# Moving the first graph layer's weights from GpSimd to VectorE, with a new placement of all stages

## The chip, the cores and the metric

The kernel runs on one core of one Trainium2 chip. Its engines (TensorE, VectorE, ScalarE, GpSimd, and the sync engine that issues the transfers) each work through their own instructions in order and wait for each other by semaphores. The metric is the time of the whole kernel on the device in microseconds; less is better.

## What is computed

Eight graphs (batch 8) of 1024 nodes with 128 features share one symmetric adjacency matrix. A two-layer graph attention net, then a four-head attention masked by the same links, each with a residual and a layer norm:

```python
def _gat(inp, adj_mask, W, a):
    h = jnp.matmul(inp, W)
    f1 = jnp.matmul(h, a[:F_, 0])
    f2 = jnp.matmul(h, a[F_:, 0])
    e = jax.nn.leaky_relu(f1[:, :, None] + f2[:, None, :], ALPHA)
    if adj_mask is not None:
        e = jnp.where(adj_mask[None, :, :] > 0, e, NEG_INF)
    att = jax.nn.softmax(e, axis=2)
    return jax.nn.elu(jnp.einsum('bij,bjf->bif', att, h))
...
out = relu(x @ mlp1_w + mlp1_b); residual = out
out = elu(_gat(relu(out), None, W_fc, a_fc)) + residual        # 256 features, no mask
out = relu(out @ mlp2_w + mlp2_b); residual = out
out = relu(elu(_gat(relu(out), adj, W_hand, a_hand)) + residual)
...
x = layernorm(x + L0(x, adj))
x = layernorm(x + L1(x, adj))     # L1: q, k, v; softmax(q k^T / sqrt(32)) masked by adj; 4 heads; output matrix
```

All of it is computed in the kernel; the arrays are f32.

## The kernel before

Everything of one batch fits in the on-chip memory, so the kernel loads x once a batch and stores the result once. The work is a hand-made software pipeline. Time is cut into **slots**, `for at in SLOTS` on each engine, 32 of them (UNITS = 8 row tiles x 4 heads) for each batch. All engines walk the same slots, each with its own `slot(at)` function; what a slot holds is looked up by `placed(stage, at)` and `through(layer, b, at)` in the table PLANS, which has one plan each for the first, second, last but one and last batch and one for all others. A number r of batch b stands for slot 32 b + r. Within a slot the order is that of the lines of the engine's `slot`; there is no other scheduling. An engine never overtakes itself, so whatever stands behind a waiting instruction waits too.

The first graph layer (slots -3 to 31 of a batch): `turn_x`, `first_mlp`, `first_h`, then the rank-one structure of leaky_relu is used. Up to factors that cancel in the softmax, the weight of node j for node i is max(r_i u_j, v_j). `factors` makes r (rrep, one value per column), `powers` makes u and v (uv), and `gat0_weights(b, k)` makes one 128x512 piece of the weight matrix pw: sixteen a batch, k = 0 to 7 for the first half of the columns, 8 to 15 for the second. Each waits, at the start of a half, for the second layer of the batch before to be through with its part of pw (f_att2). `att1` on TensorE then makes 64 products a batch, each two instructions (f32), eight for one row tile; "att1" in the plan gives its first slot and how many products each slot takes. The products of the first row tile of each half wait for each weight in turn (s_p1). `gat0_row` divides (reciprocal on VectorE, two activations on ScalarE), `elu_parts` and `gat0_elu` (GpSimd) apply the activation, `turn_z`, `second_mlp` and `second_h` lead on to the second graph layer.

The second layer (slots 31 to 51) reuses pw: `over` on ScalarE, `masked` on VectorE, 64 products `att2`, `gat1_rows`, then `gat1_min`, `elu_masked`, `elu_added`, `residual1`, `variance`, `power1` (GpSimd), `deviation1`, `norm1` (GpSimd), `turn_x1`, queries, keys and values. SP's queue stacks the halves of q and k by transfers.

The attention (`FIRST_UNIT` = 58 slots after the batch's slot 0, so beside the graph layers of the next two batches): in each slot `scores` of one unit (TensorE, into the one pair of banks pscore), `row_max` (VectorE; "max_late" says in which slots it comes last instead of early), `exponentials` (ScalarE, for the sums). Seventeen slots later the same scores once more, turned, with the row's maximum folded in: `turned_scores` into pturn, ScalarE's `turned_exponentials`, and every second slot `products` with the values. The link mask of turned scores has two ways. For the units in "mask_by_dve" VectorE takes a minimum of the scores and minusT (`mask_by_vector`, L1318) and ScalarE reads its result; for all others TensorE adds minusT by two further fp8 products (L621) and ScalarE reads the bank itself.

At the start (batch 0) VectorE also makes the masks (`links`, after each first-layer row), and TensorE and ScalarE turn and keep them in slot 25 (`turn_links`, `keep_links`). GpSimd's `slot` holds: power1, norm1, gat0_elu, gat0_weights, power2, biased. VectorE's `slot` holds, in this order: fold, mask_by_vector, f2_top, gat0_row (and links), row_max if early, gat1_rows, residual1's second part, top2, masked, top1, rows1, residual0, min, the first part of residual1, variance, deviation1, low halves of q and k, values, and the last steps of the attention, row_max if late.

Of the kernel before, what the change touches and what calls it, by code (L numbers as in the profile page):

```python
# [1492 lines left out]
```

## Time and profile before

| | us |
|---|---|
| median of 2 runs | 1293.62 (1292.66 to 1294.57) |
| the profiled execution, whole | 1292.02 |
| its span, first to last instruction | 1290.2 |
| TensorE products listed as busy | 1103.9 |
| VectorE | 897.0 |
| ScalarE | 872.4 |
| GpSimd | 423.0 |

The profile is of one execution. Busy shares are averages over stages with different limits, and the ends of TensorE's products are modelled, so that a row's mean duration is longer than the distance at which such products follow each other. Steady periods of one batch each follow one another between about 190 and 1000 us; before lies the start, in which only graph layers run, and behind it the end, in which only the attention of the last batches does.

### The profile page before, as it was taken

To read this page: it belongs to the slowest core of one execution; us is meant where nothing else is said; L and a number is where in the kernel's file an instruction comes from. 1 tells how busy PE (TensorE), PEld (TensorE's weight loads), DVE (VectorE), ACT (ScalarE), POOL (GpSimd) and SP (SyncE) were. 2 spreads that over 40 slices of the span, in tenths; PEclk is the share of its full clock that TensorE was granted. 3 is DMA by queue.
4 is the path that set the end of the run, shared out by engine and by line. 5 is a ranking of instruction groups with operands and counts; after the bars stand their busy time and mean duration, and the time that the engine had idled before them with its cause. 6 is when DMAs were issued, how large, how long until landed. Compare 5 with 4: busy or idle time off the path is not lost. (4 is left out here: it accounts for less than half of the span.)

```text
span 1290.2 us, 17303 instructions
## 1 busy us (share of the span) xinstructions
PE 1103.9 (86%) x6002; PEld 659.5 (51%) x6002; DVE 897.0 (70%) x2054; ACT 872.4 (68%) x1368; POOL 423.0 (33%) x262
## 2 busy tenths in 40 slices
PE   5778877899899999999898989898998887777774
PEld 3556754755466546655565546654665444221221
DVE  0445337877878687877877787778786778786654
ACT  3176148678976898688976897688858876644333
POOL 6910940680057202740085005710364000300000
PEclk9789889999999999999999999999999979799898
DMA  6000020003000200021000300030002000100000
GB/s 205 1 17 1 1 64 18 1 1 83 1 10 9 66 17 9 1 50 42 1 10 9 82 1 10 9 83 1 10 1 58 17 9 2 39 20 9 9 0 17
DMA packets 38037, 32.04 MB, mean 25 GB/s; under 512 B 3968, under 2 KB 30784, under 8 KB 37952
## 3 DMA queue, kind: packets, MB, share of 16 engines
q1 hardware_dynamic: 37952, 30.95, 8.7%
q8 instruction: 48, 0.79, 0.3%
q14 instruction: 37, 0.30, 0.1%
HBM read 13.96 MB, written 4.19 MB: 14 GB/s over the span
## 5 line engine op out<-in xcount | busy, mean ns | idle before, releaser
L1287 DVE CUSTOM_DVE_ANT_0 sm<-pscore,mask 128x1024 f32<-128x1024 f32 x256 | 312.2, 1220 | 106.1 <-PE pscore L585 67.1
L856 POOL TENSOR_SCALAR pw<-rrep,uv 128x512 f32<-128x512 f32 x128 | 270.4, 2124 | 234.1 <-PE px L540 228.4
L1011 ACT ACTIVATE sm<-sm,nb 128x1024 f32<-128x1024 f32 x224 | 256.1, 1144 | 41.6 <-DVE nb L1293 41.3
L492 PE MATMUL px<-hx,pw 128*128 128x257 f32 x1024 | 253.9, 393 | 19.5 <-POOL pw L856 17.9
L492 PEld LDWEIGHTS px<-hx,pw 128*128 128x128 f32 x1024 | 194.2, 195 | 63.8 <-POOL pw L856 21.1
L616 PE MATMUL pturn<-qst,kst 99*128 99x512 f16 x500 | 175.0, 391 | 40.8 <-ACT pt L1021 22.2
L1318 DVE TENSOR_TENSOR pt<-pturn,minusT 128x1024 f32<-128x1024 f32 x126 | 153.9, 1221 | 74.3 <-PE pturn L616 73.7
L585 PE MATMUL pscore<-kst,qst 96*128 96x512 f16 x512 | 157.7, 390 | 32.0 <-DVE mx L1287 30.0
L1021 ACT ACTIVATE pt<-pt 128x1024 f32<-128x1024 f32 x128 | 134.7, 1052 | 74.3 <-DVE pt L1318 74.2
L1021 ACT ACTIVATE pt<-pturn 128x1024 f32<-128x1024 f32 x124 | 126.3, 1018 | 72.5 <-PE pturn L621 71.0
L540 PEld LDWEIGHTS px<-h2x,pw 128*128 128x128 f32 x1024 | 129.2, 194 | 26.4 <-issue 7.2
L540 PE MATMUL px<-h2x,pw 128*128 128x129 f32 x1024 | 133.9, 280 | 9.9 <-DVE pw L1181 8.2
L647 PE MATMUL po<-pt,vs 128*32 128x512 f32 x1024 | 137.0, 618 | 0.4 <-ACT pt L1021 0.4
L840 POOL TENSOR_TENSOR stat<-stat,half 128x4 f32<-128x4 f32 (+1 forms) x17 | 16.7, 981 | 349.5 <-DVE stat L1238 349.4
L585 PEld LDWEIGHTS pscore<-kst,qst 96*128 96x128 f16 x512 | 38.9, 98 | 155.4 <-DVE mx L1287 90.4
L616 PEld LDWEIGHTS pturn<-qst,kst 99*128 99x128 f16 x500 | 47.3, 99 | 111.1 <-ACT pt L1021 33.9
L1181 DVE SCALAR_TENSOR_TENSOR pw<-pw,uv,maskT 128x1024 f32<-128x1024 f32 x64 | 80.5, 1281 | 33.2 <-ACT pw L969 32.9
L621 PE MATMUL pturn<-minusT,ident 128*128 128x512 fp8e5 x248 | 96.1, 387 | 0.0
L862 POOL TENSOR_TENSOR att<-att,el 128x512 f32<-128x512 f32 (+1 forms) x24 | 39.3, 1637 | 158.7 <-ACT el L930 158.7
L948 ACT ACTIVATE att<-px,rden 128x256 f32<-128x256 f32 x64 | 30.1, 470 | 90.5 <-DVE nrden L1166 65.8
L969 ACT ACTIVATE pw<-rrep,nv,uv 128x1024 f32<-128x1024 f32 x64 | 77.3, 1236 | 0.9
L467 PE MATMUL px<-wfx,r1T 128*128 128x258 f32 x256 | 64.7, 395 | 2.8 <-ACT hx L923 1.3
(171 smaller groups left out, 1393.6 us busy)
## 6 DMA issues: line engine op xcount, KB each, us to landing
el<-in_x SPq DMA_DIRECT2D x8, 512.0 KB, 4.2
xin<-in_x SPq DMA_DIRECT2D x8, 512.0 KB, 4.0
qst<-xin SPq DMA_DIRECT2D x32, 128.0 KB, 2.7
kst<-rrep SPq DMA_DIRECT2D x32, 128.0 KB, 2.6
out_y<-on SPq DMA_DIRECT2D x15, 256.0 KB, 2.3
pt<-in_adj SPq DMA_DIRECT2D x5, 512.0 KB, 7.0
qst<-xin SPq DMA_DIRECT2D x32, 64.0 KB, 2.2
kst<-rrep SPq DMA_DIRECT2D x32, 64.0 KB, 2.0
```

What stands on the lines that cost most here:

```text
L492: last = nc.tensor.matmul(px[bank_of[f_att1, b, it]][:, 0:F + 1], pw[:, jt, it * P:(it + 1) * P], hx[:, jt, 2:GW + 1], start=(jt == 0), st ...
L540: last = nc.tensor.matmul(px[bank_of[f_att2, b, n]][:, t * (D + 1):(t + 1) * (D + 1)], pw[:, jt, it * P:(it + 1) * P], h2x[:, jt, 2:HW + 1 ...
L585: last = nc.tensor.matmul(pscore[:, c * BANK:(c + 1) * BANK], qst[b % 2][0:KS, h, it * P:(it + 1) * P], kst[b % 2][0:KS, h, c * BANK:(c + ...
L616: last = nc.tensor.matmul(turned_banks(b, k)[:, i * BANK:(i + 1) * BANK], kst[b % 2][0:KX, first_head + i, jt * P:(jt + 1) * P], qst[b % 2 ...
L621: last = nc.tensor.matmul(turned_banks(b, k)[:, i * BANK:(i + 1) * BANK], ident8[:, :], minusT[:, jt, c * BANK:(c + 1) * BANK], start=Fals ...
L647: last = nc.tensor.matmul(po[h * HD:(h + 1) * HD, :], vs[b % 2][:, jt, h * HD:(h + 1) * HD], turned, start=(jt == 0), stop=(jt == NT - 1), ...
L856: nc.gpsimd.tensor_scalar(pw[:, jt, part], rrep[:, part], uv[:, 0, 0, jt:jt + 1], uv[:, 0, 1, jt:jt + 1], ALU.mult, ALU.max).then_inc(s_p1 ...
L1011: nc.scalar.activation(sm[:, n % NS, :], sm[:, n % NS, :], ACT.Exp, bias=nb[:, n:n + 1], scale=SCALE, accum_out=den[:, n:n + 1]).then_inc( ...
L1021: nc.scalar.activation(turned_buffer(b, k), turned_buffer(b, k) if by_vector else turned_banks(b, k)[:, :], ACT.Exp, scale=SCALE).then_inc ...
L1181: nc.vector.scalar_tensor_tensor(pw[:, jt, :], pw[:, jt, :], uv[:, 1, 1, jt:jt + 1], maskT[:, jt, :], ALU.add, ALU.mult).then_inc(s_p2.sem, 1)
L1287: nc.vector.tensor_tensor_reduce(out=sm[:, n % NS, :], in0=pscore[:, :], in1=mask[:, n // H, :], scale=1.0, scalar=-3.0e38, op0=ALU.add, o ...
L1318: nc.vector.tensor_tensor(turned_buffer(b, k).rearrange("p (h i) -> p h i", h=2), turned_banks(b, k)[:, :].rearrange("p (h i) -> p h i", h=2),
```

## The change

`gat0_weights` moves word for word from GpSimd's block to VectorE's, with its waits. In VectorE's `slot` it stands after residual1, top2 and the constant columns and before `masked` of the second layer. All plans get new places; 16 units of "mask_by_dve" become 11 in every plan. The plan of the last batch now has the same first part (up to "h2") as the others, and keeps its own places from "over" on. The operations, their shapes and their data stay the same. The plans None, 1 and -2 are changed exactly as plan 0.

```diff
     0: {
-        "xT": (-3,), "r1": (-2, 0), "h": (1, 1, 2, 2, 3, 3, 4, 5), "top1": (6,), "rows1": (6,), "factors1": (7,),
-        "weights": (6, 6, 8, 8, 9, 9, 9, 10, 11, 12, 13, 13, 13, 14, 15, 16),
-        "att1": (8, (1, 0, 1, 4, 1, 3, 6, 5, 4, 7, 10, 2, 1, 3, 5, 9, 2)), "elu": (19, 23, 25), "z": (23, 26),
-        "r2": (25, 28), "h2": (27, 29), "top2": (31,), "factors2": (31,), "over": (31, 32, 32, 33, 34, 34, 35, 36),
-        "att2": (32, (1, 0, 2, 0, 3, 7, 13, 9, 3, 7, 8, 6, 5)), "min": (45,), "elu2": (45, 46),
-        "residual1": (47, 48), "variance": (49,), "norm1": (50,), "x1T": (51,), "q": (53,), "k": (52,), "v": (57,),
-        "den": (27, 46), "rdn": (28, 48), "mul": (36, 51), "proj": (37, 54), "ln2": (38, 55), "norm2": (45, 56),
-        "products": (20, (1, 0, 0, 2, 0, 0, 0, 2, 0, 0, 1, 0, 0, 1, 0, 1, 0, 1, 1, 1, 0, 0, 1, 0, 0, 1, 1, 0, 1, 1)),
-        "exp_first": (0, 1, 3, 5, 6, 14, 15, 20, 21, 22, 25, 26, 29, 31),
-        "max_late": (0, 4, 5, 14, 15, 16, 17, 19, 21, 22, 24, 25, 26, 30, 31), "scores_late": (12, 22, 25),
-        "turned_first": (7, 8, 9, 12, 17, 20, 23, 27, 29), "fold": (14, 30), "shift": (14, 30),
-        "mask_by_dve": (0, 4, 7, 8, 10, 11, 13, 14, 16, 17, 18, 19, 20, 25, 30, 31),
+        "xT": (-3,), "r1": (-2, -1), "h": (0, 0, 1, 1, 2, 3, 4, 5), "top1": (6,), "rows1": (6,), "factors1": (6,),
+        "weights": (8, 9, 9, 11, 11, 11, 12, 12, 12, 13, 13, 14, 14, 14, 16, 17),
+        "att1": (8, (1, 0, 1, 1, 5, 8, 1, 6, 7, 3, 6, 5, 2, 3, 3, 7, 5)), "elu": (18, 22, 25), "z": (23, 26),
+        "r2": (25, 28), "h2": (27, 29), "top2": (30,), "factors2": (30,), "over": (31, 32, 32, 33, 34, 35, 35, 36),
+        "att2": (35, (3, 3, 12, 3, 14, 11, 2, 9, 7)), "min": (45,), "elu2": (45, 46), "residual1": (46, 47),
+        "variance": (47,), "norm1": (50,), "x1T": (52,), "q": (52,), "k": (53,), "v": (57,), "den": (27, 46),
+        "rdn": (28, 47), "mul": (35, 51), "proj": (37, 54), "ln2": (39, 55), "norm2": (44, 56),
+        "products": (21, (1, 1, 1, 0, 1, 0, 1, 0, 0, 0, 1, 1, 0, 1, 0, 0, 1, 1, 0, 1, 0, 1, 0, 0, 1, 1, 0, 1, 1)),
+        "exp_first": (0, 3, 4, 5, 14, 20, 23, 25, 26, 27, 30),
+        "max_late": (3, 4, 6, 13, 14, 15, 16, 20, 21, 24, 25, 26, 27, 31),
+        "scores_late": (3, 10, 11, 12, 15, 21, 22), "turned_first": (7, 8, 10, 17, 20, 22), "fold": (14, 30),
+        "shift": (14, 30), "mask_by_dve": (1, 7, 8, 11, 13, 15, 17, 25, 27, 29, 31),
     },
...
     -1: {
-        "xT": (-3,), "r1": (-2, 0), "h": (0, 0, 1, 1, 2, 2, 3, 4), "top1": (6,), "rows1": (6,), "factors1": (7,),
-        "weights": (9, 10, 10, 10, 11, 12, 12, 12, 13, 13, 13, 14, 14, 16, 17, 18),
-        "att1": (10, (3, 0, 0, 12, 2, 2, 11, 2, 7, 3, 2, 1, 5, 3, 11)), "elu": (19, 23, 25), "z": (24, 26),
-        "r2": (25, 28), "h2": (29, 30), "top2": (31,), "factors2": (31,), "over": (31, 32, 34, 34, 34, 35, 35, 35),
-        "att2": (34, (2, 1, 6, 0, 4, 15, 8, 4, 10, 4, 10)), "min": (45,), "elu2": (45, 46), "residual1": (47, 48),
-        "variance": (49,), "norm1": (50,), "x1T": (51,), "q": (53,), "k": (52,), "v": (60,), "den": (), "rdn": (),
+        "xT": (-3,), "r1": (-2, -1), "h": (0, 0, 1, 1, 2, 3, 4, 5), "top1": (6,), "rows1": (6,), "factors1": (6,),
+        "weights": (8, 9, 9, 11, 11, 11, 12, 12, 12, 13, 13, 14, 14, 14, 16, 17),
+        "att1": (8, (1, 0, 1, 1, 5, 8, 1, 6, 7, 3, 6, 5, 2, 3, 3, 7, 5)), "elu": (18, 22, 25), "z": (23, 26),
+        "r2": (25, 28), "h2": (27, 29), "top2": (30,), "factors2": (30,), "over": (31, 32, 34, 34, 34, 35, 35, 35),
+        "att2": (34, (2, 1, 6, 0, 4, 15, 8, 4, 10, 4, 10)), "min": (45,), "elu2": (45, 46), "residual1": (46, 47),
+        "variance": (47,), "norm1": (50,), "x1T": (52,), "q": (52,), "k": (53,), "v": (60,), "den": (), "rdn": (),
         "mul": (36, 52, 53), "proj": (37, 53, 54), "ln2": (39, 54, 56), "norm2": (41, 56, 58),
-        "products": (20, (1, 0, 0, 2, 0, 0, 0, 2, 0, 0, 1, 0, 0, 1, 0, 1, 0, 1, 1, 1, 0, 0, 1, 0, 0, 1, 1, 0, 1, 1)),
+        "products": (21, (1, 1, 1, 0, 1, 0, 1, 0, 0, 0, 1, 1, 0, 1, 0, 0, 1, 1, 0, 1, 0, 1, 0, 0, 1, 1, 0, 1, 1)),
         "exp_first": (1, 3, 4, 5, 6, 7, 8, 9, 13, 15, 17, 19, 21, 22, 26, 30),
         "max_late": (1, 4, 7, 16, 19, 21, 22, 25, 26, 27, 28, 29, 30, 31),
         "scores_late": (2, 3, 4, 5, 14, 20, 23, 25, 27, 28, 30),
         "turned_first": (0, 1, 2, 4, 5, 6, 8, 10, 14, 15, 17, 26, 27, 29), "fold": (14, 30), "shift": (14, 30),
-        "mask_by_dve": (0, 4, 7, 8, 10, 11, 13, 14, 16, 17, 18, 19, 20, 25, 30, 31),
+        "mask_by_dve": (1, 7, 8, 11, 13, 15, 17, 25, 27, 29, 31),
     },
...
@@ -846,16 +846,6 @@
                 nc.gpsimd.tensor_tensor(y[:, :, :], y[:, :, :], bos[:, :].unsqueeze(1).to_broadcast([P, NT, D]),
                                         ALU.add).then_inc(s_bias.sem, 1)
 
-            def gat0_weights(b, k):
-                c, jt = k // NT, k % NT
-                if jt == 0:
-                    after(pool, f_att2.full, b - 1, (c + 1) * NT // 4)
-                    after(pool, s_uv[0], b, 2)
-                    after(pool, s_r[0], b, c + 1)
-                part = slice(c * BANK, (c + 1) * BANK)
-                nc.gpsimd.tensor_scalar(pw[:, jt, part], rrep[:, part], uv[:, 0, 0, jt:jt + 1], uv[:, 0, 1, jt:jt + 1],
-                                        ALU.mult, ALU.max).then_inc(s_p1.sem, 1)
-
             def gat0_elu(b, g):
                 part = slice(*GROUPS[g])
                 after(pool, s_e2, b, g + 1)
@@ -875,8 +865,6 @@
                     norm1(b)
                 for b, g in placed("elu", at - 1):
                     gat0_elu(b, g)
-                for b, k in placed("weights", at):
-                    gat0_weights(b, k)
                 for b, i in placed("ln2", at):
                     power2(b, i)
                 for b, _ in placed("x1T", at):
@@ -1159,6 +1147,16 @@
                 nc.vector.tensor_scalar(rrep[:, c * BANK:(c + 1) * BANK], src[:, :], top[:, n, 0:1], R_TOP,
                                         ALU.add, ALU.min).then_inc(f_row[n].done.sem, 1)
 
+            def gat0_weights(b, k):
+                c, jt = k // NT, k % NT
+                if jt == 0:
+                    after(dve, f_att2.full, b - 1, (c + 1) * NT // 4)
+                    after(dve, s_uv[0], b, 2)
+                    after(dve, s_r[0], b, c + 1)
+                part = slice(c * BANK, (c + 1) * BANK)
+                nc.vector.tensor_scalar(pw[:, jt, part], rrep[:, part], uv[:, 0, 0, jt:jt + 1], uv[:, 0, 1, jt:jt + 1],
+                                        ALU.mult, ALU.max).then_inc(s_p1.sem, 1)
+
             def gat0_row(b, it):
                 src = filled(f_att1, b, it)
                 nc.vector.reciprocal(rden[:, it:it + 1], src[:, F:F + 1]).then_inc(s_rden.sem, 1)
@@ -1403,6 +1401,8 @@
                 for b, k in placed("r1", at):
                     if b == 0 and k == FK - 1:
                         attention_columns()
+                for b, k in placed("weights", at):
+                    gat0_weights(b, k)
                 for b, jt in placed("over", at):
                     if b == 0 and jt == 0:
                         dve.wait_ge(s_mtc.sem, NT)
```

## Rows read from the trace of the kernel before

**Rows 1.** The page, part 1: busy us (share of the span) and instructions, by engine.
```profile
PE 1103.9 (86%) x6002; PEld 659.5 (51%) x6002; DVE 897.0 (70%) x2054; ACT 872.4 (68%) x1368; POOL 423.0 (33%) x262
```

**Rows 2.** Stretches (us from start): length, busy us (count) by engine, clock, DMA; last: att2's products alone.
```profile
26.00:62.00 36.00, 24.35 (x78) 16.40 (x78) 11.67 (x21) 4.10 (x10) 35.67 (x16) 0.76 0.00 0
...
445.00:583.00 138.00, 129.19 (x728) 79.93 (x729) 109.36 (x256) 110.96 (x178) 50.72 (x31) 1.00 0.09 24
...
126.67:142.64 15.97, 8.60 (x63) 8.43 (x62) 0.87 0.01 2
```

**Rows 3.** Timeline of a steady period: start us, length us, engine, line, instructions, [idle before, releaser].
```profile
506.98 16.68 POOL L856 TENSOR_SCALAR pw<-rrep,uv 128x512 f32<-128x512 f32 x8 [23.80 <-PE px L540]
...
507.38 0.38 PE L616 MATMUL pturn<-qst,kst 99*128 99x512 f16 x1
...
508.03 0.38 PE L621 MATMUL pturn<-minusT,ident 128*128 128x512 fp8e5 x1
...
644.72 16.82 POOL L856 TENSOR_SCALAR pw<-rrep,uv 128x512 f32<-128x512 f32 x8 [23.79 <-PE px L540]
```

**Rows 4.** Timeline of the start, 20 to 80 us.
```profile
26.33 35.73 POOL L856 TENSOR_SCALAR pw<-rrep,uv 128x512 f32<-128x512 f32 x16 [5.65 <-ACT rrep L961]
...
42.82 14.96 PE L492 MATMUL px<-hx,pw 128*128 128x257 f32 x60 [0.76 <-POOL pw L856]
...
44.15 0.17 DVE L1164 RECIPROCAL rden<-px 128x1 f32<-128x1 f32 x1 [18.05 <-PE px L492]
...
64.33 1.21 DVE L1132 TENSOR_REDUCE rowtop<-vs 128x1 f32<-128x1024 bf16 x1
...
76.42 0.17 DVE L1164 RECIPROCAL rden<-px 128x1 f32<-128x1 f32 x1 [0.64 <-PE px L492]
```

**Rows 5.** Timeline of the start, 100 to 190 us.
```profile
122.15 5.75 PE L540 MATMUL px<-h2x,pw 128*128 128x129 f32 x50
...
123.15 0.15 DVE L1190 TENSOR_SCALAR rden<-px 128x2 f32<-128x2 f32 x1
...
123.99 0.61 DVE L1199 SCALAR_TENSOR_TENSOR att<-hmean,dead,att 128x128 f32<-128x128 f32 x2
...
126.67 33.44 POOL L856 TENSOR_SCALAR pw<-rrep,uv 128x512 f32<-128x512 f32 x16 [46.23 <-PE px L540]
...
142.64 0.16 DVE L1190 TENSOR_SCALAR rden<-px 128x2 f32<-128x2 f32 x1 [9.34 <-PE px L540]
...
156.94 0.17 DVE L1238 TENSOR_TENSOR stat<-stat 128x8 f32<-128x8 f32 x1
...
160.07 1.66 POOL L835 TENSOR_TENSOR stat<-stat,half 128x8 f32<-128x8 f32 x1
```

**Rows 6.** Groups by line: busy us, mean ns, idle before; and the list of waits.
```profile
L856 POOL TENSOR_SCALAR pw<-rrep,uv 128x512 f32<-128x512 f32 x128 | 270.4, 2124 | 234.1 <-PE px L540 228.4 <-ACT rrep L961 5.7
...
L1318 DVE TENSOR_TENSOR pt<-pturn,minusT 128x1024 f32<-128x1024 f32 x126 | 153.9, 1221 | 74.3 <-PE pturn L616 73.7 <-issue 0.3
...
L621 PE MATMUL pturn<-minusT,ident 128*128 128x512 fp8e5 x248 | 96.1, 387 | 0.0
...
PEld px L492 <- POOL pw L856: 21.1, 17, 1.8
```

**Rows 7.** Single lines of VectorE: least/median/greatest ns, first and last start us, form.
```profile
L1206 DVE TENSOR_SCALAR el<-att x8: 693/750/1167, 144.5 to 1082.2; 128x1024 f32<-128x1024 f32 x8
...
L1221 DVE SCALAR_TENSOR_TENSOR att<-att,xin x8: 1225/1572/1745, 152.5 to 1093.3; 128x1024 f32<-128x1024 f32 x8
...
L1333 DVE COPY on<-rdn x14: 426/427/428, 294.5 to 1171.4; 128x512 f32<-128x512 f32 x14
...
L1159 DVE TENSOR_SCALAR rrep<-px,top x32: 740/743/752, 24.7 to 1026.1; 128x512 f32<-128x512 f32 x32
...
L1287 DVE CUSTOM_DVE_ANT_0 sm<-pscore,mask x256: 1206/1223/1227, 186.1 to 1221.7; 128x1024 f32<-128x1024 f32 x128
```

**Rows 8.** Waits between 583 and 721 us (one period): us in total, times, longest us.
```profile
PEld pscore L585 <- DVE mx L1287: 6.0, 7, 1.0
```

More of the change, by code:

```diff
@@ new lines @@
+        "shift": (14, 30), "mask_by_dve": (1, 7, 8, 11, 13, 15, 17, 25, 27, 29, 31),
+    },
+    0: {
+        "xT": (-3,), "r1": (-2, -1), "h": (0, 0, 1, 1, 2, 3, 4, 5), "top1": (6,), "rows1": (6,), "factors1": (6,),
+        "weights": (8, 9, 9, 11, 11, 11, 12, 12, 12, 13, 13, 14, 14, 14, 16, 17),
[4 rows of a table added]
+        "rdn": (28, 47), "mul": (35, 51), "proj": (37, 54), "ln2": (39, 55), "norm2": (44, 56),
+        "products": (21, (1, 1, 1, 0, 1, 0, 1, 0, 0, 0, 1, 1, 0, 1, 0, 0, 1, 1, 0, 1, 0, 1, 0, 0, 1, 1, 0, 1, 1)),
+        "exp_first": (0, 3, 4, 5, 14, 20, 23, 25, 26, 27, 30),
+        "max_late": (3, 4, 6, 13, 14, 15, 16, 20, 21, 24, 25, 26, 27, 31),
+        "scores_late": (3, 10, 11, 12, 15, 21, 22), "turned_first": (7, 8, 10, 17, 20, 22), "fold": (14, 30),
+        "shift": (14, 30), "mask_by_dve": (1, 7, 8, 11, 13, 15, 17, 25, 27, 29, 31),
+    },
@@ new lines @@
+    1: {
+        "xT": (-3,), "r1": (-2, -1), "h": (0, 0, 1, 1, 2, 3, 4, 5), "top1": (6,), "rows1": (6,), "factors1": (6,),
+        "weights": (8, 9, 9, 11, 11, 11, 12, 12, 12, 13, 13, 14, 14, 14, 16, 17),
[4 rows of a table added]
+        "rdn": (28, 47), "mul": (35, 51), "proj": (37, 54), "ln2": (39, 55), "norm2": (44, 56),
+        "products": (21, (1, 1, 1, 0, 1, 0, 1, 0, 0, 0, 1, 1, 0, 1, 0, 0, 1, 1, 0, 1, 0, 1, 0, 0, 1, 1, 0, 1, 1)),
+        "exp_first": (0, 3, 4, 5, 14, 20, 23, 25, 26, 27, 30),
+        "max_late": (3, 4, 6, 13, 14, 15, 16, 20, 21, 24, 25, 26, 27, 31),
+        "scores_late": (3, 10, 11, 12, 15, 21, 22), "turned_first": (7, 8, 10, 17, 20, 22), "fold": (14, 30),
+        "shift": (14, 30), "mask_by_dve": (1, 7, 8, 11, 13, 15, 17, 25, 27, 29, 31),
@@ L74 @@
     },
     -2: {
-        "xT": (-3,), "r1": (-2, 0), "h": (1, 1, 2, 2, 3, 3, 4, 5), "top1": (6,), "rows1": (6,), "factors1": (7,),
-        "weights": (6, 6, 8, 8, 9, 9, 9, 10, 11, 12, 13, 13, 13, 14, 15, 16),
[4 rows of a table removed]
-        "den": (27, 46), "rdn": (28, 48), "mul": (36, 51), "proj": (37, 54), "ln2": (38, 55), "norm2": (45, 56),
-        "products": (20, (1, 0, 0, 2, 0, 0, 0, 2, 0, 0, 1, 0, 0, 1, 0, 1, 0, 1, 1, 1, 0, 0, 1, 0, 0, 1, 1, 0, 1, 1)),
-        "exp_first": (0, 1, 3, 5, 6, 14, 15, 20, 21, 22, 25, 26, 29, 31),
@@ L85 @@
-        "max_late": (0, 4, 5, 14, 15, 16, 17, 19, 21, 22, 24, 25, 26, 30, 31), "scores_late": (12, 22, 25),
-        "turned_first": (7, 8, 9, 12, 17, 20, 23, 27, 29), "fold": (14, 30), "shift": (14, 30),
-        "mask_by_dve": (0, 4, 7, 8, 10, 11, 13, 14, 16, 17, 18, 19, 20, 25, 30, 31),
+        "xT": (-3,), "r1": (-2, -1), "h": (0, 0, 1, 1, 2, 3, 4, 5), "top1": (6,), "rows1": (6,), "factors1": (6,),
+        "weights": (8, 9, 9, 11, 11, 11, 12, 12, 12, 13, 13, 14, 14, 14, 16, 17),
[4 rows of a table added]
+        "rdn": (28, 47), "mul": (35, 51), "proj": (37, 54), "ln2": (39, 55), "norm2": (44, 56),
@@ L88 @@
+        "products": (21, (1, 1, 1, 0, 1, 0, 1, 0, 0, 0, 1, 1, 0, 1, 0, 0, 1, 1, 0, 1, 0, 1, 0, 0, 1, 1, 0, 1, 1)),
+        "exp_first": (0, 3, 4, 5, 14, 20, 23, 25, 26, 27, 30),
+        "max_late": (3, 4, 6, 13, 14, 15, 16, 20, 21, 24, 25, 26, 27, 31),
+        "scores_late": (3, 10, 11, 12, 15, 21, 22), "turned_first": (7, 8, 10, 17, 20, 22), "fold": (14, 30),
+        "shift": (14, 30), "mask_by_dve": (1, 7, 8, 11, 13, 15, 17, 25, 27, 29, 31),
     },
     -1: {
-        "xT": (-3,), "r1": (-2, 0), "h": (0, 0, 1, 1, 2, 2, 3, 4), "top1": (6,), "rows1": (6,), "factors1": (7,),
@@ L91 @@
-        "weights": (9, 10, 10, 10, 11, 12, 12, 12, 13, 13, 13, 14, 14, 16, 17, 18),
[4 rows of a table removed]
+        "xT": (-3,), "r1": (-2, -1), "h": (0, 0, 1, 1, 2, 3, 4, 5), "top1": (6,), "rows1": (6,), "factors1": (6,),
+        "weights": (8, 9, 9, 11, 11, 11, 12, 12, 12, 13, 13, 14, 14, 14, 16, 17),
[4 rows of a table added]
         "mul": (36, 52, 53), "proj": (37, 53, 54), "ln2": (39, 54, 56), "norm2": (41, 56, 58),
-        "products": (20, (1, 0, 0, 2, 0, 0, 0, 2, 0, 0, 1, 0, 0, 1, 0, 1, 0, 1, 1, 1, 0, 0, 1, 0, 0, 1, 1, 0, 1, 1)),
+        "products": (21, (1, 1, 1, 0, 1, 0, 1, 0, 0, 0, 1, 1, 0, 1, 0, 0, 1, 1, 0, 1, 0, 1, 0, 0, 1, 1, 0, 1, 1)),
@@ L101 @@
         "turned_first": (0, 1, 2, 4, 5, 6, 8, 10, 14, 15, 17, 26, 27, 29), "fold": (14, 30), "shift": (14, 30),
-        "mask_by_dve": (0, 4, 7, 8, 10, 11, 13, 14, 16, 17, 18, 19, 20, 25, 30, 31),
+        "mask_by_dve": (1, 7, 8, 11, 13, 15, 17, 25, 27, 29, 31),
     },
```

14 lines of the change are left out of this document (removed), and 24 rows, old and new, of the table PLANS.

## The prediction

> **What bounds the kernel now.** I read the page's shares first: TensorE leads with 86%, VectorE 70%, ScalarE 68%, GpSimd 33% [rows 1]. An average says little here, so I cut the span at its stages [rows 2]. One steady period (first-layer weights of one batch start at 506.98, those of the next at 644.72: 137.7 us apart [rows 3]) holds 129.2 us of TensorE, 109.4 of VectorE, 111.0 of ScalarE and 50.7 of GpSimd. So in the steady part TensorE is closest to its limit, the other two follow, and GpSimd has room. Before the first row maximum at 186.1 us [rows 7] it is the other way round: in 26 to 62 us TensorE is listed for 24.4 us, GpSimd for 35.7 of 36.0, at a granted clock of 0.76 [rows 2].
>
> Then the order of events at the start, in the timeline [rows 4]. The sixteen weight instructions of batch 0 run on GpSimd from 26.33 for 35.7 us. TensorE takes its first products one at a time as they come, VectorE reads the first finished row at 44.15, the eighth at 76.42. The same happens once more from 126.67 to 160 [rows 5]. Over the whole trace TensorE's weight loads waited 21.1 us for GpSimd, in 17 waits [rows 6]; that is the number of first-half weights of two batches and little more, so in the steady part the weights come in time.
>
> **The change, part by part.**
>
> *Weights.* 128 instructions of 128x512 f32 leave GpSimd (2124 ns each, 270.4 us in all [rows 6]) and go to VectorE. The trace has no such form there. Nearest rows [rows 7]: a 128x1024 f32 tensor_scalar from and to SBUF took 693 ns at best; a 128x512 f32 copy in SBUF 427 ns; a 128x512 tensor_scalar out of PSUM with a pointer operand 743 ns. Kind and place of the data are those of the first two, and two pointers are read, so I take 0.50 us, between 0.43 and 0.75. Per batch 16 x 0.50 = 8.0 us more on VectorE (6.9 to 12), and 16 x 2.12 = 34 us less on GpSimd.
>
> *Masks.* mask_by_dve goes from 16 to 11 units in every plan. Each unit that leaves saves VectorE 1.22 us and costs TensorE two fp8 products [rows 6]. Their listed 387 ns is not their price, as ends are modelled: four products of 512 columns start between 507.38 and 508.03, one each 0.22 us [rows 3]. So a unit costs TensorE 0.44 us. Per batch: VectorE 5 x 1.22 = -6.1, TensorE 5 x 0.44 = +2.2. ScalarE does one exponential of 128x1024 either way: nothing.
>
> *Contention that goes.* A VectorE operation with two SBUF inputs, 128x1024, took 1225 ns at best and 1745 at worst; the tensor_scalar above 693 to 1167 [rows 7]. The long ones lie beside GpSimd's weights. With these gone I take back 0.5 us for each of two large ones a batch: -1.0 (bounds 0 and -2).
>
> VectorE's balance is 8.0 - 6.1 - 1.0 = +0.9 us a period (-1.2 to +5.9), so 110 of 138; TensorE's is +2.2, so 131 listed.
>
> *New order in the queues.* The weights now stand in slots 8 to 17 of a batch's period, next to the products that read them (also from slot 8), where GpSimd had a lead of two slots. In VectorE's slot they come behind the mask, the early row maximum and the second layer's rows, and they wait for f_att2 of the batch before. That wait costs nothing of its own: VectorE reads the same banks in gat1_rows just ahead. Where a delay would reach TensorE is slot 12, whose five products want weights 6 and 7 of the same slot: gat1_rows, 1.45 us from 123.15 on [rows 5], and two weights of 0.5 make 2.5 us on VectorE, against a turned unit, a score and three products on TensorE, 12 x 0.22 = 2.6 us. Hidden, just; up to 1 us a period if this cover is thin. Behind these products on TensorE stand turned scores and, through them, ScalarE's exponentials. No DMA is added, and SP's queue waits for the same events. GpSimd's remaining work (elu sums, norm, powers) waits for the same engines as before.
>
> *The rest of the layout* (att2 from slot 35 instead of 32, products from 21 instead of 20, residual and variance earlier, x1T later) moves work within the period and adds none. I give it zero, with 2 us a period either way.
>
> **The sum.** The start, step by step. (a) Batch 0: with a weight every 0.50 us the first row needs 8, about 4 us after 26.3, and is read near 31.6 instead of 44.15. TensorE then works through 64 products of two instructions. In the stretch of 60 instructions from 42.82 one took 0.25 us, at the steady rate 0.22: 28 to 32 us from 27, plus one transpose with its wait. So the eighth row is read at 57 to 62 instead of 76.42; I take -17. The links' operations on VectorE between the rows (the largest of three is 1.21 us [rows 4]) fit beside a row's 3.5 us. (b) Batch 1 beside att2 of batch 0: from 126.67 to 142.64 TensorE did 63 instructions of att2 [rows 2] at 5.75 / 50 = 0.115 us [rows 5], 7 us, and those of the first row of first-layer products, 3 us: 10 us of work in 16. -6, and in the new plan nearly all of att2 lies ahead of these products, -2 more. (c) Batch 0's variance ended at 157.1, but the power on GpSimd ran at 160.07, right after the last weight [rows 5]: -3. (d) Given back: weights now precede min and the residual on VectorE in that chain, five or more of 0.5 us and a wait for a row: +3.5. Sum -24.5 (-14 to -30). From there to the first row maximum the steps stay the same.
>
> Steady part: of +2.2 us on TensorE and +0.9 on VectorE I let 1.0 a period come through, because TensorE still idles 9 us of 138, most of it before scores (6.0 us of one period for row maxima [rows 8]). Over about 6.5 periods at the limit: +6.5. The tail (the last batch has no next one whose weights to make) I give 0, with 3 either way.
>
> 1290.2 - 24.5 + 6.5 = 1272.2 us of span; the profiled execution's time lies 1.8 above its span, so 1274 us. (The median of the runs shown is 1.6 over that execution, within their scatter.)
>
> **A rule against the change.** The row has GpSimd at 2.12 us for a 128x512 pass with one tensor input [rows 6], four to five times the 0.43 us row of VectorE [rows 7]. The Trainium skill, "GPSIMD Engine Reference", section Engine selection, says that a one-input elementwise operation runs roughly at line rate on GpSimd; by that the start would gain nothing, and the time would be about 1299. The trace doesn't agree, so it gets no chance.
>
> **The rivals.**
>
> *TensorE is not the limit (faster).* The weight loads are busy for only 51% of the span [rows 1], and product ends are modelled. If VectorE's row maxima set the period, 40 fewer long operations in front of them and the contention gone count, and the period stays or shortens by up to 2 us: 1292 - 24.5 - 0 to 13, so 1254 to 1267. Against it: only 9 of 138 us are without a listed product. The Trainium skill, "Trainium Kernel Development and Optimization", section Performance Expectations, calls matmul busy time a bad metric and weight-load busy time a good one; by it the +2.2 us vanish, which is this rival.
>
> *The start gives little.* If the chain of batch 0 is held by the links, the mask copies and the second layer, only part of (a) and (c) arrive, -10 to -14: 1284 to 1289. Against: those steps come after the eighth row.
>
> *VectorE becomes the bound (slower).* Should a weight run like the PSUM row, 0.75 us, VectorE gets 16 x 0.75 - 6.1 - 1.0 = +4.9 us a period, in ten slots that also hold row maxima, and TensorE's products and all behind them wait for it; with TensorE's +2.2 the period grows by 7.1. 6.5 x 7.1 = 46, less about 22 at the start: 1316. It costs more than it brings from 3.8 us a period on (24.5 / 6.5). Against: VectorE has 28 us free in a period.
>
> **Chances.** Forecast (1267 to 1283) 0.5; faster rival 0.3; little at the start 0.13; slower rival 0.07. Some 2% is what a measurement of this kernel tells from no change, 1267.7 and 1319.5 here: faster by more 0.37, within 0.59, slower by more 0.04. The range 1250 to 1294 leaves out the slower rival and what lies below the faster one; the likeliest case alone spans 1265 to 1285.
>
> **What would show it.** GpSimd near 150 us busy instead of 423. VectorE's 128x512 weights x128 with their mean: 0.50, or 0.43, or 0.75. The first reciprocal near 31.6, the first row maximum near 161 instead of 186.1. The fp8 products 80 more, VectorE's masks 40 fewer. The distance of equal points of two batches: 139 if right, below 138 for the faster rival, above 141.5 if I am wrong to the slow side. The two-input operation of 128x1024 near 1.22 us throughout. A granted clock well above 0.76 in the stretch of batch 0's products.

## The result and the profile after

The changed kernel takes 1239.2 us (median of 2 runs, 1239.12 to 1239.28) against 1293.62: 0.9579 of the time before, interval 0.9538 to 0.9621. It was timed once more later, beside other kernels (e17 below): 1233.35 us, 0.9526 (0.9512 to 0.9539). 1274 us was forecast, so the gain was 54.4 us where 19.6 were forecast, nearly three times as much.

The page of the changed kernel, part 1 (busy us, share of the span, instructions), against [rows 1]:

```profile
PE 1109.3 (90%) x6082; PEld 662.8 (54%) x6082; DVE 897.9 (73%) x2142; ACT 866.1 (70%) x1368; POOL 154.3 (12%) x134
```

VectorE is as busy as before to the microsecond, TensorE has 5 us more listed, and yet 53 us of span are gone (1290.2 before, 1237.5 now). Busy times cannot say where; the gaps shrank. Its stretches (length, busy us and count by engine, clock, transfers), against [rows 2]:

```profile
26.00:62.00 36.00, 33.76 (x162) 28.20 (x160) 32.75 (x62) 13.04 (x26) 3.67 (x2) 0.95 0.01 1
158.00:282.00 124.00, 109.27 (x562) 74.39 (x561) 92.17 (x220) 86.09 (x144) 15.37 (x13) 0.94 0.10 26
418.00:554.00 136.00, 130.64 (x740) 80.12 (x737) 108.85 (x267) 110.04 (x178) 17.39 (x15) 1.00 0.09 24
```

In 26 to 62 us TensorE does 162 instructions instead of 78, at a granted clock of 0.95 instead of 0.76. In the steady part 130.6 of 136 us are listed for it, 129.2 of 138 before.

The timeline of the start, against [rows 4]:

```profile
27.65 4.20 DVE L1157 TENSOR_SCALAR pw<-rrep,uv 128x512 f32<-128x512 f32 x9
...
28.35 24.48 PE L492 MATMUL px<-hx,pw 128*128 128x257 f32 x104 [1.81 <-DVE pw L1157]
...
33.78 0.17 DVE L1162 RECIPROCAL rden<-px 128x1 f32<-128x1 f32 x1 [1.93 <-PE px L492]
...
59.59 0.17 DVE L1162 RECIPROCAL rden<-px 128x1 f32<-128x1 f32 x1 [0.70 <-PE px L492]
...
132.84 1.89 POOL L835 TENSOR_TENSOR stat<-stat,half 128x8 f32<-128x8 f32 x1 [69.23 <-DVE stat L1236]
```

Nine weights take 4.2 us; on GpSimd the first nine took 18.5. TensorE goes through 52 products without a gap. Groups and single lines, against [rows 6, 7]:

```profile
L1157 DVE TENSOR_SCALAR pw<-rrep,uv 128x512 f32<-128x512 f32 x128 | 63.3, 541 | 0.1
...
L1219 DVE SCALAR_TENSOR_TENSOR att<-att,xin x8: 1224/1226/1228, 128.9 to 1051.5; 128x1024 f32<-128x1024 f32 x8
...
L1285 DVE CUSTOM_DVE_ANT_0 sm<-pscore,mask x256: 1214/1225/1226, 157.8 to 1171.0; 128x1024 f32<-128x1024 f32 x128
```

A weight costs VectorE 0.541 us. The two-input operation is 1.226 us every time, where it was up to 1.745. The first row maximum starts at 157.8 instead of 186.1.

The span divided at the first row maximum of each batch:

| | before | after | difference |
|---|---|---|---|
| first row maximum | 186.1 | 157.8 | -28.3 |
| first period | 119.8 | 124.4 | +4.6 |
| five steady periods | 691.5 | 679.3 | -12.2 |
| next to last | 130.4 | 121.2 | -9.2 |
| last batch's maxima | 93.8 | 88.3 | -5.5 |
| from the last maximum | 68.6 | 66.5 | -2.1 |

The sum is -52.7. The +4.6 is not the change's: the stretch from 158 us on had a granted clock of 0.94 in this one profile, and in that of e17, the same kernel, it was 119.9 long at 0.99.

### The profile page after: what moved, and what is told of

Its sections match the earlier page's. It is cut to its first block and busy times, and to the rows that moved or that the text cites. A ratio compares the mean times of both kernels' runs of the same rounds, so it can differ in the third digit from the quotient of the medians.

```text
span 1237.5 us, 17420 instructions
## 1 busy us (share of the span) xinstructions
PE 1109.3 (90%) x6082; PEld 662.8 (54%) x6082; DVE 897.9 (73%) x2142; ACT 866.1 (70%) x1368; POOL 154.3 (12%) x134
## 5 line engine op out<-in xcount | busy, mean ns | idle before, releaser
L1009 ACT ACTIVATE pt<-pturn 128x1024 f32<-128x1024 f32 x166 | 169.0, 1018 | 109.0 <-PE pturn L621 108.1
L492 PE MATMUL px<-hx,pw 128*128 128x257 f32 x1024 | 242.9, 383 | 2.3 <-DVE pw L1157 2.3
L492 PEld LDWEIGHTS px<-hx,pw 128*128 128x128 f32 x1024 | 191.1, 191 | 37.9 <-issue 6.4
L616 PE MATMUL pturn<-qst,kst 99*128 99x512 f16 x500 | 180.8, 389 | 32.4 <-ACT pt L1009 19.7
L621 PE MATMUL pturn<-minusT,ident 128*128 128x512 fp8e5 x332 | 128.8, 388 | 0.0
L1316 DVE TENSOR_TENSOR pt<-pturn,minusT 128x1024 f32<-128x1024 f32 x84 | 102.8, 1223 | 33.9 <-PE pturn L616 33.5
L1009 ACT ACTIVATE pt<-pt 128x1024 f32<-128x1024 f32 x88 | 92.2, 1048 | 38.0 <-DVE pt L1316 37.4
L835 POOL TENSOR_TENSOR stat<-stat,half 128x8 f32<-128x8 f32 x8 | 14.8, 1848 | 496.9 <-DVE stat L1236 496.9
L1157 DVE TENSOR_SCALAR pw<-rrep,uv 128x512 f32<-128x512 f32 x128 | 63.3, 541 | 0.1
```

The lines of the kernel that those rows point to most:

```text
L492: last = nc.tensor.matmul(px[bank_of[f_att1, b, it]][:, 0:F + 1], pw[:, jt, it * P:(it + 1) * P], hx[:, jt, 2:GW + 1], start=(jt == 0), st ...
L616: last = nc.tensor.matmul(turned_banks(b, k)[:, i * BANK:(i + 1) * BANK], kst[b % 2][0:KX, first_head + i, jt * P:(jt + 1) * P], qst[b % 2 ...
L621: last = nc.tensor.matmul(turned_banks(b, k)[:, i * BANK:(i + 1) * BANK], ident8[:, :], minusT[:, jt, c * BANK:(c + 1) * BANK], start=Fals ...
L1009: nc.scalar.activation(turned_buffer(b, k), turned_buffer(b, k) if by_vector else turned_banks(b, k)[:, :], ACT.Exp, scale=SCALE).then_inc ...
L1316: nc.vector.tensor_tensor(turned_buffer(b, k).rearrange("p (h i) -> p h i", h=2), turned_banks(b, k)[:, :].rearrange("p (h i) -> p h i", h=2),
```

## Experiments

"Old" and "new" below are the kernel before and the changed one. Line numbers of VectorE and GpSimd differ a little between kernels. The period is the mean distance of the first row maxima of batches 1 to 6, from each trace. Each ratio is to runs of the kernel before timed beside that run, so its own median differs a little from line to line (1291.8 to 1294.3).

| run | time us | to before, interval | first maximum | period |
|---|---|---|---|---|
| before (first profile) | 1293.62 | 1 | 186.1 | 138.3 |
| new, again (e17) | 1233.35 | 0.953 (0.951 to 0.954) | 155.9 | 135.9 |
| e1 old places, weights on VectorE | 1277.05 | 0.988 (0.984 to 0.992) | 160.6 | 140.0 |
| e2 new places and masks, weights on GpSimd | 1262.16 | 0.977 (0.973 to 0.981) | 185.1 | 136.0 |
| e3 new, the old 16 masks | 1272.69 | 0.985 (0.981 to 0.988) | 155.9 | 140.9 |
| e9 new, 16 masks around its own 11 | 1288.18 | 0.995 (0.993 to 0.997) | 157.1 | 142.9 |
| e4 old, the new 11 masks | 1320.68 | 1.021 (1.016 to 1.026) | 188.4 | 140.6 |
| e8 old, 11 of its own 16 masks | 1303.79 | 1.009 (1.006 to 1.011) | 188.3 | 139.0 |
| e5 new graph layers, old attention | 1339.49 | 1.036 (1.033 to 1.038) | 157.6 | 150.4 |
| e6 old graph layers, new attention | 1315.94 | 1.019 (1.016 to 1.021) | 160.7 | 145.7 |
| e7 new, residual to k put back | 1279.65 | 0.991 (0.988 to 0.993) | 160.5 | 141.2 |
| e10 new, x1T, q, k put back | 1261.08 | 0.975 (0.972 to 0.977) | 159.1 | 139.3 |
| e11 old, residual to k as in new | 1327.70 | 1.026 (1.023 to 1.029) | 187.0 | 143.5 |
| e12 old, residual and variance early | 1305.69 | 1.009 (1.007 to 1.011) | 186.0 | 139.6 |
| e14 old, short norm | 1277.34 | 0.987 (0.985 to 0.990) | 186.9 | 135.2 |
| e15 = e10 with short norm | 1240.37 | 0.959 (0.957 to 0.962) | 159.8 | 135.8 |
| e16 new, short norm | 1234.00 | 0.954 (0.952 to 0.957) | 156.8 | 135.9 |
| e13, e18 new, last batch 16 masks | 1235.65, 1234.94 | 0.955, 0.954 | 159.3, 156.3 | 135.9 |

e14, e15 and e16 leave out most of the norm's columns, as told below, and serve as probes alone.

Many of the totals that I expected of these runs were missed. e4, e5, e6, e7, e9, e10, e11 and e12 all came out above every range given, e8 between its two, and e2, e13, e17 and e18 a few us outside theirs. Taking a piece of one plan into the other cost more than I thought, nearly every time.

**Engine against places.** e1 takes the changed code with PLANS of before. In all plans but the last batch's the weights need VectorE's places, as by the order of the code (not run) a second half at slot 11 would block it: it would wait for an att2 that needs a row maximum behind it.

```diff
-        "weights": (6, 6, 8, 8, 9, 9, 9, 10, 11, 12, 13, 13, 13, 14, 15, 16),
+        "weights": (8, 9, 9, 11, 11, 11, 12, 12, 12, 13, 13, 14, 14, 14, 16, 17),
```

> The weights are made by VectorE, in the slots that the changed kernel gives them; every other place and the 16 masks of VectorE are those of the kernel before. Theory A (the start comes from the engine of the weights, the shorter period from the new places): first row maximum near 158 us instead of 186.1, period 138 to 141 us because VectorE now has 8.7 us more in it, total 1268 to 1285. Theory B (the shorter period comes from fewer masks by VectorE): the same start, period 140 to 142, total 1280 to 1290. Theory C (the shorter period comes from GpSimd being quiet and from weights that are made beside their products): period near 136, total 1240 to 1250.

e2 is its counterpart: code of before, PLANS of the changed kernel.

> All places and the 11 masks of the changed kernel, but the weights stay on GpSimd. Theory A: the start is as before (first row maximum near 186), the period near 136 if GpSimd keeps pace with the products that now stand in the same slots, else up to 139 with waits of TensorE for pw of 1 to 3 us a period: total 1267 to 1290. Theory B: the same 1267. Theory C: period 138 or more, total 1290 to 1310.

The two split the result. With the weights on VectorE the first maximum is at 160.6 in the old places; with them on GpSimd it stays at 185.1 in the new ones. The period goes the other way: 140.0 in e1, 136.0 in e2. The power of the layer norm, once a batch, shows e2's distance (timeline of GpSimd):

```profile
540.66 1.66 POOL L957 TENSOR_TENSOR stat<-stat,half 128x8 f32<-128x8 f32 x1 [8.65 <-DVE stat L1360]
676.69 1.66 POOL L957 TENSOR_TENSOR stat<-stat,half 128x8 f32<-128x8 f32 x1 [8.66 <-DVE stat L1360]
```

and the changed kernel's is 135.85:

```profile
518.79 1.87 POOL L835 TENSOR_TENSOR stat<-stat,half 128x8 f32<-128x8 f32 x1 [56.94 <-DVE stat L1236]
654.64 1.87 POOL L835 TENSOR_TENSOR stat<-stat,half 128x8 f32<-128x8 f32 x1 [56.93 <-DVE stat L1236]
```

So the engine of the weights made the start, -25 to -29 us, and the places with their masks made the shorter period, as theory A had it; theory C, a quiet GpSimd, is out. The two stretches at the end go with the places as well: they are 130.4 and 93.8 us long in e1 as before the change, 121.2 and 88.4 in e2 as after it. In the new places 8.7 us more on VectorE and 34 less on GpSimd change the period by less than 0.2 us; in the old ones moving the weights cost 1.7 us.

**The number of masks, and which.** Four kernels change mask_by_dve alone.

```diff
 e3 (new) and e4 (old): the other kernel's list
 e8 (old)  +"mask_by_dve": (0, 7, 8, 11, 13, 16, 18, 20, 25, 30, 31),
 e9 (new)  +"mask_by_dve": (1, 4, 7, 8, 11, 13, 15, 17, 18, 20, 22, 25, 27, 29, 30, 31),
```

> The changed kernel with the 16 masks by VectorE of the kernel before. TensorE gets 2.2 us less a period, VectorE 6.1 us more. Theory A: period 136 to 137.5, total 1240 to 1252. Theory B: period 138 or more, total 1258 to 1275. If TensorE alone sets the period it falls below 135.8 and the total to 1225 to 1235.

> The kernel before with the 11 masks by VectorE of the changed one, nothing else. Theory A: start as before, period 138 to 140 us, total 1292 to 1308. Theory B: period near 136, total 1270 to 1280.

> The kernel before with 11 masks by VectorE that are all among its own 16: units 0, 7, 8, 11, 13, 16, 18, 20, 25, 30, 31. With the changed kernel's 11 it took 1320.7. If the number decides (TensorE's 2.2 us a period and a longer hold of the bank of turned scores), it is again 1310 to 1325. If it was the wrong units for that order of scores and maxima, 1290 to 1302.

> The changed kernel with 16 masks by VectorE that contain its own 11: 4, 18, 20, 22 and 30 are added. With the 16 of the kernel before it took 1272.7. If the number decides (VectorE's +6.1 us a period against TensorE's -2.2), again 1265 to 1280. If the units decide, 1240 to 1258, and if TensorE alone set the period, below 1235.

In the new places 16 masks cost 5 to 7 us a period, in the old ones 11 cost 0.7 (e8) or 2.3 (e4), and more at the end. e8 did not come down to the time of before, as the theory of the wrong units wanted, nor up to e4: number and choice both count. e9 is worse than e3, so it is no matter of keeping the new units. Fewer masks are a gain only in places made for them. Neither theory had this: e3 lies where theory B wanted it, e4 above both.

**Halves of the layout.** e5 gives the changed kernel the old exp_first, max_late, scores_late, turned_first, products and mask_by_dve; e6 gives these new lists to e1.

> The changed kernel, but the attention's own lists (exp_first, max_late, scores_late, turned_first, products, mask_by_dve) are those of the kernel before; weights on VectorE and all graph-layer places are new. If the shorter period comes from the new graph-layer places (the stall at turn_x1 and those at projection and node_top gone, 5 us a period), period 136 to 137.5, total 1240 to 1252. If the attention's lists carry it, or the two fit only each other, period 139 or more, total 1262 to 1285.

> The other half: graph-layer places of before, except that the weights are on VectorE in their new slots; the attention's lists and the 11 masks are those of the changed kernel. If the attention's lists carry the gain, period near 136, total 1240 to 1250. If the graph-layer places carry it, period 138 to 140 with the stall at turn_x1 still there, total 1260 to 1275. If both fit only each other, period 141 or more, total 1280 to 1300.

Both halves alone are slower than either kernel. There is no half to credit.

**One group.** The end of the second layer was put back in the changed kernel (e7; e10 only x1T, q, k) and put forward in the old one (e11; e12 only residual1 and variance).

```diff
 e7: -"residual1": (46, 47), "variance": (47,), "x1T": (52,), "q": (52,), "k": (53,)
     +"residual1": (47, 48), "variance": (49,), "x1T": (51,), "q": (53,), "k": (52,)
```

> The changed kernel with the end of the second graph layer put back: residual1 (47, 48), variance 49, x1T 51, q 53, k 52. If this group carries the period's gain, the stall of TensorE at turn_x1 (2.4 us a period before, none after) comes back and the period is 138 to 138.5, total 1253 to 1260. If it is one of many small things, period 136 to 137, total 1239 to 1248.

> The changed kernel with only x1T, q and k back in slots 51, 53, 52; residual1 and variance stay early (46, 47 and 47). In the changed kernel the norm on GpSimd ends some 2.7 us before TensorE comes to turn_x1, and one slot is 4.2 us. If it is the place of turn_x1 against the end of the norm, a stall of about 1.5 us a period comes back: period 137 to 138, total 1246 to 1256. If the late residual and variance made the loss of the run with the whole group put back, 1239 to 1245.

> The kernel before, weights on GpSimd and 16 masks, with this one group as in the changed kernel: residual1 (46, 47), variance 47, x1T 52, q 52, k 53. If the end of the second layer is a gain by itself, its stall at turn_x1 (2.4 us a period) goes: period near 136, total 1272 to 1282. If the group fits only the rest of the new layout, 1290 to 1310.

One slot earlier for turn_x1 costs 3.4 us a period (e10). I had expected about 1.5. The waits of e10, over the whole span (us, times, longest):

```profile
PE px L681 <- POOL x L980: 26.0, 8, 6.5
```

TensorE comes to turn_x1 before the norm on GpSimd is through. It did so before the change too. There the norm runs from 553.1 to 559.4, and the first turned piece is (timeline)

```profile
559.53 0.63 PE L559 MATMUL px<-ident,x 128*128 128x128 f32 x4 [1.83 <-POOL x L868]
```

and in the changed kernel, where the norm is through at 532.3 and nothing waits:

```profile
526.06 6.24 POOL L858 TENSOR_SCALAR x<-att,stat 128x128 f32<-128x128 f32 x8 [1.49 <-DVE stat L1245]
...
534.99 1.07 PE L559 MATMUL px<-ident,x 128*128 128x128 f32 x8
```

This is the longest of three waits of TensorE that the changed kernel no longer has. The kernel before in 300 to 850 us, four periods (us, times, longest):

```profile
PE px L559 <- POOL x L868: 7.3, 4, 1.8
PE px L665 <- DVE att L1218: 4.6, 4, 1.1
PE px L474 <- DVE f2top L1144: 4.5, 4, 1.1
```

The second is `projection`, the third the transpose at the head of the second layer (`node_top`). From the first row maximum of batch 2 to that of batch 6, TensorE's products have 9.8 us of gaps a period before and 5.4 after: 2.1 less at turn_x1, 1.0 and 1.1 less at the other two, 1.3 less before turned scores, 1.2 more elsewhere. Its additional mask products, 2.2 us, taken off, 2.2 us remain, and over these four periods the distance fell by 2.3. The wait at turn_x1 is also not enough to explain a period: the first piece waits for nothing in e3, e5 and e11, and their periods are 140.9, 150.4 and 143.5.

**Taking the stall out.** To see whether this wait is a cause or a sign, norm1 writes 16 of 128 columns from batch 2 on and leaves out the rest; nothing is moved. The power lies elsewhere and stays.

```diff
+                    some = slice(0, D if b < 2 else 16)
-                    nc.gpsimd.tensor_scalar(x1[b % 2][:, it, :], x2[:, it, :], stat[:, 8, it:it + 1],
+                    nc.gpsimd.tensor_scalar(x1[b % 2][:, it, some], x2[:, it, some], stat[:, 8, it:it + 1],
```

> The kernel before; from batch 2 on the norm on GpSimd (norm1) writes 16 of 128 columns, so x1 keeps old values in the others. TensorE then no longer waits at turn_x1. If that stall (2.4 us a period) is what the new places saved, period near 136, total 1274 to 1282. If TensorE only waits elsewhere, 1286 to 1294.

> The changed kernel with x1T, q and k back in 51, 53, 52 (1261.1, period 139.8) and the short norm: 16 of 128 columns from batch 2 on. If that run lost its time because turn_x1 came before the norm was done, period 136 to 137, total 1240 to 1248. If it lost it through the order of turn_x1, q and k against the other work, still 1254 to 1262.

> The changed kernel with the same short norm. Its norm ends 2.7 us ahead of turn_x1 already, so nothing should change: period 135.9, total 1236 to 1240. Clearly below 1234 would mean that the norm holds something else too (gat0_elu behind it on GpSimd, or the first layer's rows on ScalarE that wait for s_norm).

In the group of the norm a piece of 128x128 takes 0.80 us and one of 128x16 0.43, so the norm's eight pieces end 2.9 us sooner (e14):

```profile
L992 POOL TENSOR_SCALAR x<-att,stat 128x16 f32<-128x16 f32 x48 | 19.8, 433 | 7.2 <-DVE stat L1371 7.2
```

The old kernel falls from 138.3 to 134.6 us a period over the first four, 135.2 over all five (the fifth is 137.4), e10 from 139.3 to 135.8, and the control e16, which had no stall, stays at 135.9. So the wait is a cause. In the old places it costs more than its own length: 1.8 us listed before the first product (2.3 before its weight load), 3.1 to 3.7 in the period.

Part of that is TensorE's clock. The granted clock of both kernels is 1.00 in most of the steady part, but in two of the five periods before the change it falls to 0.50, the lower of its two levels (1.2 GHz), just behind this wait; in e10, where the wait is 2.8 us, it falls at this wait in each of the five. Stretches of the kernel before and of e10, and ten products in the latter (timeline):

```profile
421.70:425.10 3.40, 3.40 (x11) 2.25 (x10) 1.23 (x1) 3.37 (x5) 2.60 (x2) 0.50 0.00 0
...
535.20:542.00 6.80, 6.08 (x19) 4.94 (x20) 1.45 (x3) 4.82 (x9) 5.21 (x3) 0.50 0.12 39
...
538.51 4.07 PE L614 MATMUL px<-hx,pw 128*128 128x257 f32 x10
```

The ten take 0.41 us each; the eight before the wait took 0.24. Before the change the two periods with such a stretch are 138.9 us long, the others 137.7, 137.7 and 138.3. In e10 the three with 6.8 us of it are 139.8 to 139.9, the two with half of that 138.2 and 138.5. With the short norm there is none in the five periods of e15 and e16 and in the first four of e14; the fifth, 137.4 long, has one. So in e10 half of this low stretch is worth some 1.5 of the 4 us that its first three periods lose against the changed kernel. In the old places 3.2 us a period remain between periods without any (137.7 and 134.5). Why that is more than the wait was not traced. Nor does the clock fall each time: behind the same wait of 1.8 us at 559.5 it stays at 1.00.

**Mending it with the whole computation.** e12 puts the old kernel's residual1 in (46, 47) and variance in 47.

> The kernel before with residual1 in (46, 47) instead of (47, 48) and variance in 47 instead of 49; turn_x1, q and k stay in 51, 53, 52. The whole computation is done. The short norm brought the period of the kernel before from 138.3 to 134.5 by ending the norm earlier. If that is a matter of the norm's end alone, starting the chain a slot earlier does the same: period 134.5 to 136.5, total 1272 to 1282. If an earlier residual and variance on VectorE push row maxima back by what they bring, 1286 to 1300.

It missed both ranges. VectorE comes to elu_added a slot early and stands there for ScalarE, with row maxima behind it; between 300 and 990 us TensorE's scores wait 11.0 us for them (5 times, up to 3.3), which the kernel before does not do. The norm starts 18.2 us after elu_added, against 14.9 in the old kernel (538.26 to 553.14), and TensorE still waits, though 0.6 us instead of 1.8 (timeline):

```profile
539.83 1.23 DVE L1333 SCALAR_TENSOR_TENSOR att<-att,el 128x1024 f32<-128x1024 f32 x1 [3.44 <-ACT el L1061]
...
558.01 6.24 POOL L991 TENSOR_SCALAR x<-att,stat 128x128 f32<-128x128 f32 x8 [1.58 <-DVE stat L1370]
...
564.40 0.63 PE L682 MATMUL px<-ident,x 128*128 128x128 f32 x4 [0.64 <-POOL x L991]
```

The edit could not do what I wanted of it. The chain's last steps, `deviation1` on VectorE and the norm on GpSimd, are both placed by "norm1", slot 50, which neither this run nor the change moves. In e12 the power is ready at 551.3 and deviation1 begins at 557.07. An earlier norm1 with the whole computation was not run.

In e11 turn_x1 no longer waits at all, but the period is 143.5. Between 300 and 990 us TensorE's scores wait 11.7 us for row maxima there (9 times, up to 3.3) and the query and key products 8.7 us for xT from ScalarE (4 times); before, the one is not listed and the other is 0.6. The same group saves 5 us a period in one layout (the changed kernel against e7) and costs 5 in the other.

**The last batch.**

> The changed kernel with the 16 masks of before in the last batch's plan alone. The last two stretches between row maxima were 121.2 and 88.3 us long against 130.4 and 93.8 before, the end 66.5 against 68.6. If fewer masks in the last batch made part of that, the last stretches are 2 to 5 us longer, total 1241 to 1245. If not, 1237 to 1240.

> The changed kernel once more, beside the next one. Its period is 135.9; the stretch after the first row maximum was 124.4 us at a granted clock of 0.94 in the one profile and 119.9 at 0.99 in two runs whose places there are the same. If that was chance of the clock, total 1234 to 1238; if not, 1239 again.

> The changed kernel with the 16 masks of before in the last batch's plan alone, as in e13_last16 (1235.65 against 1239.2). If the last batch's masks matter, 2 to 5 us below the changed kernel of the same chip; if not, within 1 us of it.

e18 and e17, side by side, differ by 1.6 us, within the scatter of e18's runs (1233.88 to 1238.25): fewer masks in the last batch bring nothing measurable, and the 9.2 us of the next to last stretch do not come from them (121.1 and 121.3 us in e13 and e18). e13's lead over the changed kernel's first timing goes with that timing's longer first period (124.4 us against 119.9). Unlike what the section on the change says of the last batch's plan, its residual1, variance, x1T, q, k and products moved too. With residual1 to k put back (e7) that stretch is 131.0, with x1T, q and k alone (e10) 125.5, with the old masks in all plans (e3) 127.3. No version here beats the changed kernel.

## Why the prediction was wrong

**The start, right.** -24.5 was forecast, -28.3 and, in e17, -30.2 came. The first row was read at 33.8 (30.6 in e17; forecast 31.6), the eighth at 59.6 (56.4; forecast 57 to 62). The rival "the start gives little" fell, and so did the rule of the Trainium skill, "GPSIMD Engine Reference", section Engine selection, that a one-input operation runs roughly at line rate on GpSimd: the trace has 0.541 us on VectorE against 2.12 on GpSimd. The steps can be read off the two traces [rows 4, 5]. (a), to the eighth row, gave -16.8 (forecast -17). (b), from there to the end of batch 0's att2 (142.6 before, 117.4 after), gave -8.4 (-8). (c), from the variance's last step (156.9 before, 132.6 after) to the power (160.07 and 132.84), gave -2.9 (-3). (d), from att2 to the variance, gave back 0.9 where 3.5 were forecast, and the way from the power to the first maximum is 1.0 shorter. So (d) was mis-sized.

**The price of a weight, right.** 0.50 was taken, 0.541 measured. The slower rival needed 0.75.

**Contention, right in size and unimportant.** The two-input operations run at 1.226 us throughout. But e2, in the new places, keeps the weights on GpSimd, and its two-input operations take 1.226 us too: there they no longer fall beside the weights. Its period is the changed kernel's.

**Masks and weights in the period, right in sign for the old places, too small.** Of TensorE's +2.2 and VectorE's +0.9, 1.0 was to come through. In the old places e8 measures +0.7 for fewer masks alone (e4, with the changed kernel's own list, +2.3) and e1 +1.7 for the weights alone. The sum would be 2.4 or 4.0; no run has both.

**The failed step: "The rest of the layout ... moves work within the period and adds none. I give it zero, with 2 us a period either way".** From e1 to the changed kernel places and masks together turn 140.0 into 135.9. If e8's and e1's +0.7 and +1.7 may be added to 138.3, that gives 140.7, and the new places are worth about 4.8 us a period where zero stood (6.4 with e4's +2.3). Together with their masks they give a further 9.2 and 5.5 us in the two stretches at the end, where +1.0 a period and, for the tail, zero with 3 either way were forecast. The work was equal, the waits were not. The signs stood in the profile: a product of turn_x1 waited for the norm once a period. I did not ask of each group that moved which wait it ends. Here it is turn_x1 one slot later: with x1T, q and k alone put back the wait returns (e10, 2.8 us; e7, with residual and variance back too, 3.6).

A misreading stood behind it. The prediction says that TensorE's 9 idle us of 138 stand mostly before scores, 6.0 us for row maxima [rows 8]. That row is of the weight loads (PEld), which run beside the products. In the same window no wait of a product for a row maximum is listed; the products' gaps stand before turned scores and at the three places named above, all of which the layout could and did touch.

How much of the 4.8 us is the wait at turn_x1 is shown only from both sides: taking it out gives 3.1 to 3.7 us in the old places (e14), and bringing it back into the new costs 3.4 (e10), of which the low clock is a part. The waits at projection and node_top, which ended too, were not taken out by themselves. With the stall gone the old kernel has the shorter period of the two (134.6 against 135.9); its total stays higher for its start and its end.

**The faster rival** had the sign of the period and came closer in size, 1254 to 1267, but not by the mechanism it gave. It counted on fewer masks in front of VectorE's row maxima and on contention that goes. Contention is out (e2). Fewer masks shorten the period by 5 us in the new places, although TensorE gets 2.2 more (e3), and so far it was right; in the old places they lengthen it (e8, e4), so they did nothing without the new layout, which the rival does not name. Its argument against stands: TensorE has 130.6 of 136 us listed now. The 15 us of the two last stretches belong to the layout with its masks (e1 against e2); which wait ended there was not traced.

## What to carry to other kernels

In a pipeline of in-order engines whose slots are laid out by hand or by a search, equal work in other places is a change of its own, with its own price: list for each moved group the wait at its consumer before and after. A wait at the engine nearest its limit can cost more than its own length: here the granted clock sometimes fell right behind it, and the products after the wait ran slower. When a chain is moved earlier, look up which place its last step is bound to. And one part of a jointly laid-out plan, tried alone, says little: here both halves were slower than both wholes.

## What was not expected of the hardware

A wait of 2.8 us of TensorE once a period, in a stretch otherwise full, was followed each time by a granted clock of 0.50 (e10); behind the wait of 1.8 us in the kernel before it fell in two of five periods. At the start, 26 to 62 us, the clock was 0.76 with 24.4 of 36 us listed for TensorE, and 0.95 with 33.8. Over the span it was 0.931 in e5, the slowest run, and 0.964 in the changed kernel.

How busy TensorE is does not settle it alone. The same instructions in the first period took 124.4 us in the changed kernel's first profile, at 0.94, and 119.9 in e17's, at 0.99, and the two timings of that kernel lay 6 us apart.
